# Mask after SiLU for three of five score blocks, other fillers at the start, and a new order around the last state products

## The edit

Of each group's three score blocks only the second still gets its mask through TensorE. The first block (two heads, 128x512) is multiplied by a 0/1 tile after SiLU on VectorE, the third (last keys, 128x256) on GpSimd; the value products wait for both. The 0/1 tile `keep` and the term `masked` are made on GpSimd, the first half's early in the scans, the second half's after them, and the mask's loads are issued behind the 2 MB `soft` pack. At the start 12 fillers stand in place of 10, 6 in place of 1 before the wait for the inner weights, and the second half's transposes follow the first half's tap rows. The first product of the last state pair moves from VectorE to GpSimd. The query splits of the first half stand up to a step earlier, the projection of the mixer's second half comes ahead of the first scores, and GpSimd's clearing of two tiles follows the first masks.

```diff
-WARM_START, WARM_ROWS, WARM_COPY, WARM_NORM, WARM_GATHER = 10, 1, 2, 9, 4
+WARM_START, WARM_INNER, WARM_COPY, WARM_NORM, WARM_GATHER = 12, 6, 2, 9, 4
...
+        def mask_part(n, i, eng, ops):
+
+            b = n // G
+            heads = 2 if i < 2 else 1
+            eng.wait_ge(s["keep_ready"], b + 1)
+            eng.wait_ge(s["xa_ready"], 3 * n + i + 1)
+            part = weights[n % 3][:, 2 * i:2 * i + heads, :]
+            ops.tensor_tensor(part, part, keep[:, i // 2, b:b + 1, :].to_broadcast([P, heads, S]),
+                              ALU.mult).then_inc(s["xm_ready%d" % (i == 2)], 1)
...
-                if pk == "mixer":
+                if pk == "soft":
                     sp.dma_start(mask_i[:, 0, :, :], mask_d).then_inc(s["ld_mask"], 16)
...
# GpSimd: mask_terms
-                nc.gpsimd.tensor_scalar(masked[:, :, b, :], mask_i[:, :, b, :], 0.0, MASKED_SCORE, ALU.is_equal,
+                nc.gpsimd.tensor_scalar(keep[:, :, b, :], mask_i[:, :, b, :], 0.0, 0.0, ALU.is_equal,
+                                        ALU.is_equal).then_inc(s["keep_ready"], 1)
+                nc.gpsimd.tensor_scalar(masked[:, b, :], mask_i[:, 0, b, :], 0.0, MASKED_SCORE, ALU.is_equal,
                                         ALU.mult).then_inc(s["masked_ready"], 1)
...
# GpSimd: weigh and the last products
-                pool.wait_ge(s["h_ready"], 2 * p + 2)
+                pool.wait_ge(s["h_ready"], 2 * p + (2 if p + 2 < NB * PAIRS else 1))
...
+            def end_weigh():
+
+                pool.wait_ge(s["h_ready"], 2 * NB * PAIRS - 1)
+                pool.wait_ge(s["c_ready"], NB * PAIRS)
+                pool.wait_ge(s["y_added"], NB * PAIRS - 2)
+                nc.gpsimd.tensor_tensor(hc[:, 1, 0], hst[:, NS - 2], cbc[:, 1, 0:1, :].to_broadcast([P, DH, S]),
+                                        ALU.mult).then_inc(s["end_hc_ready0"], 1)
...
             for p in range(NB * PAIRS - 1):
+                if p == PAIRS + 5:
+                    less_high_queries()
+                if p == PAIRS + 6:
+                    low_queries()
                 weigh(p)
+                if p == 1:
+                    mask_terms(0)
...
-                if p == PAIRS + 1:
-                    mask_terms(0)
...
-                if p == PAIRS + 3:
-                    mask_terms(1)
-                if p == PAIRS + 5:
-                    less_high_queries()
-                if p == PAIRS + 6:
-                    low_queries()
+            end_weigh()
             norm(1, 1)
+            pool.wait_ge(s["xn_ready"], at_ln(1, 1))
+            mask_part(0, 2, pool, nc.gpsimd)
+            mask_part(1, 2, pool, nc.gpsimd)
+            mask_part(2, 2, pool, nc.gpsimd)
             nc.gpsimd.memset(tails[:, :, :, KR:32], 0.0).then_inc(s["pads_zeroed"], 1)
             nc.gpsimd.memset(vaug[:, :, :, :], 0.0).then_inc(s["zeroed"], 1)
...
+            mask_part(3, 2, pool, nc.gpsimd)
+            mask_terms(1)
             norm(2, 0)
+            for g in range(G):
+                mask_part(G + g, 2, pool, nc.gpsimd)
...
# VectorE
             moments(0, 0)
+            scaled(0, 0)
             moments(0, 1)
-            scaled(0, 0)
             scaled(0, 1)
...
-            for k in range(2):
-                v.tensor_tensor(hc[:, 1, k], hst[:, NS - 2 + k], cbc[:, 1, k:k + 1, :].to_broadcast([P, DH, S]),
-                                ALU.mult).then_inc(s["last_hc_ready"], 1)
+            v.tensor_tensor(hc[:, 1, 1], hst[:, NS - 1], cbc[:, 1, 1:2, :].to_broadcast([P, DH, S]),
+                            ALU.mult).then_inc(s["end_hc_ready1"], 1)
             gated(1)
...
             scaled(1, 1)
+            mask_part(0, 0, dve, v)
+            mask_part(1, 0, dve, v)
+            mask_part(2, 0, dve, v)
             outputs(0, 0)
             split_queries(1)
+            mask_part(3, 0, dve, v)
             outputs(0, 1)
...
             choose(2, 0)
+            mask_part(G, 0, dve, v)
             weigh_half(2, 0, 0, 0)
+            mask_part(G + 1, 0, dve, v)
+            weigh_half(2, 0, 0, 1)
+            mask_part(G + 2, 0, dve, v)
             outputs(1, 0)
-            weigh_half(2, 0, 0, 1)
+            mask_part(G + 3, 0, dve, v)
...
# ScalarE: the high and middle parts of the first half's queries now ahead of rows_c, the middle part a step earlier
...
# TensorE
             norm(0, 0)
-            norm(0, 1)
-            keep_warm(WARM_ROWS, 0)
+            keep_warm(WARM_INNER, 0)
             pe.wait_ge(s["ld_inner"], 16)
...
             tap_rows(0)
+            norm(0, 1)
             convolved(0)
...
-                if p == PAIRS + 5:
-                    silu_queries(0)
...
                 if p >= 1:
                     gather(p - 1)
+                if p == PAIRS + 4:
+                    silu_queries(0)
...
# TensorE: scores
-                    n = 2 if i < 2 else 1
-                    mm(ps[:, bank, 0:n * S].rearrange("p (j t) -> p j t", j=n), identb[:, :],
-                       masked[:, i // 2, b:b + 1, :].to_broadcast([P, n, S]), stop=False, skip_group_check=True)
+                    if i == 1:
+                        mm(ps[:, bank, :].rearrange("p (j t) -> p j t", j=2), identb[:, :],
+                           masked[:, b:b + 1, :].to_broadcast([P, 2, S]), stop=False, skip_group_check=True)
...
# TensorE: values
                 pe.wait_ge(s["xa_ready"], 3 * (n + 1))
+                pe.wait_ge(s["xm_ready0"], n + 1)
+                pe.wait_ge(s["xm_ready1"], n + 1)
...
             gather(NB * PAIRS - 1)
+            project(1)
             scores(0, 0)
-            project(1)
             scores(0, 1)
             scores(0, 2)
```

More of the change, by code:

```diff
@@ L183, in build @@
         valid = sb("valid_tile", [P, TILES])
-        masked = sb("masked", [P, 2, NB, S], BF16)
+        masked = sb("masked", [P, NB, S], BF16)
+        keep = sb("keep", [P, 2, NB, S], BF16)
         identb = sb("identb", [P, P], BF16)
@@ L290, in build @@
             ssm_psum dt_psum part_hi parts_ready relu_ready exp_ready soft_ready small_ready log_ready lr_ready du_ready delta_ready
-            b_psum c_psum da_ready c_ready dbu_ready h_ready hc_ready first_hc_ready last_hc_ready y_added
-            edge_decays edges_ready edge_added yg_ready mix_out masked_ready identb_ready
+            b_psum c_psum da_ready c_ready dbu_ready h_ready hc_ready first_hc_ready end_hc_ready0 end_hc_ready1 y_added
+            edge_decays edges_ready edge_added yg_ready mix_out masked_ready keep_ready xm_ready0 xm_ready1 identb_ready
             xk_full xk_high xk_rest xk_middle xk_low xk_slots xq_full xq_high xq_rest xq_middle xq_low xq_slots0 xq_slots1
@@ L496, in weigh @@
                     for k in range(2):
+                        pool.wait_ge(s["h_ready"], 2 * p + k + 1)
                         nc.gpsimd.tensor_tensor(hc[:, p % 2, k], hst[:, 2 * i + k],
@@ L1230, in _ @@
                     edge_decays()
+                if p == PAIRS + 5:
+                    act.wait_ge(s["xq_psum"], 1)
+                    for to, signal in ((qparts[:, 0, 0, :], "xq_high"), (q_rest[:, 0], "xq_full")):
+                        a.activation(to, ps[:, SILU_Q_BANK[0], 0:S], ACT.Identity, bias=xa["bq"]).then_inc(s[signal], 1)
+                if p == PAIRS + 6:
+                    act.wait_ge(s["xq_rest"], 1)
+                    a.copy(qparts[:, 0, 1, :], q_rest[:, 0]).then_inc(s["xq_middle"], 1)
                 rows_c(p)
@@ L1514, in gather @@
                     else:
-                        pe.wait_ge(s["last_hc_ready"], k + 1)
+                        pe.wait_ge(s["end_hc_ready%d" % k], 1)
                     ins = mm(ps[:, Y_BANK[p // PAIRS], :], ident, hc[:, p % 2, k].rearrange("p a t -> p (a t)"),
@@ L1637, in scores @@
                             ins = mm(ps[:, bank, half_cols(k)], kz[:, h % 2, h // 2, :], q_slots[:, b, h // 2, :],
-                                     start=False, skip_group_check=True)
+                                     start=i == 0, skip_group_check=True)
                     else:
@@ L1642, in scores @@
                             ins = mm(ps[64 * k:64 * k + 64, bank, 0:S], kz_last[:, hp].rearrange("p j k -> p (j k)"),
-                                     q_slots[:, b, hp, :], start=False, skip_group_check=True)
+                                     q_slots[:, b, hp, :], skip_group_check=True)
                     ins.then_inc(s["xs_psum"], 1)
```

## The computation

```python
# mixer: h = exp(delta*A)*h + delta*B*u, per channel and state (16 states), y = sum over states of h*C
x = x + mixer(layernorm(x))
# masked SiLU attention, 16 heads of 8 features, 154 keys
scores = einsum('bhqd,bhkd->bhqk', q, k) * HEAD_DIM ** -0.5
scores = where(mask == 0, -1e9, scores)
attn = silu(scores)                        # 0 where the mask is 0
x = x + einsum('bhqk,bhkd->bhqd', attn, v) @ Wo.T
```

## Baseline

| | |
|---|---|
| time, median of 3 runs | 193.27 us (192.64 to 193.63) |
| profiled execution, own time | 193.06 us |
| its span, slowest core (all cores) | 191.2 us (187.2 to 191.2) |
| mean granted TensorE clock of the cores | 0.968 to 0.981 |
| busy in the span: TensorE, VectorE, ScalarE, GpSimd | 164.3, 124.0, 108.5, 68.7 us |
| share of the chain that ended last: TensorE, VectorE, ScalarE, GpSimd | 42%, 24%, 11%, 8% |
| identity matmuls of the mask (L1406, ps<-masked,identb) | 24, 8.9 us busy |
| SiLU of scores (L1305), 128x512 and 128x256 | median 0.592 us, shortest 0.384 us |
| making the mask terms (L482, GpSimd) | 2, 1.94 us each |

### Its profile

The page is one execution under the profiler, slowest core; times in us unless marked ns, Lnnn a source line. Parts: engine busy times, 40 slices in busy tenths (PEclk is TensorE's granted clock), DMA queues, the critical chain, the costliest instruction groups (busy, mean ns, idle before and its releaser), DMA issues.

```text
span 191.2 us, 2792 instructions; the slowest of 8 cores (187.2 to 191.2 us)
## 1 busy us (share of the span) xinstructions
PE 164.3 (86%) x923; PEld 97.2 (51%) x929; DVE 124.0 (65%) x275; ACT 108.5 (57%) x282; POOL 68.7 (36%) x72
## 2 busy tenths in 40 slices
PE   7799556798698979997969889989899998889992
PEld 2368422235355745542533744465357795346940
DVE  4557999999999999994344342437971015356345
ACT  3129996967867769895629466206745340148200
POOL 2111237749987988881230010002431000108010
PEclk9999988999999999999988999999999999999999
DMA  5899950000000000012002200000000000000000
GB/s 83 239 345 324 336 187 0 2 3 9 16 15 16 13 5 0 14 29 69 0 0 60 55 0 3 0 0 0 3 2 0 0 3 0 0 3 0 0 2 14
DMA packets 6894, 8.85 MB, mean 46 GB/s; under 512 B 2912, under 2 KB 5728, under 8 KB 6624
## 3 DMA queue, kind: packets, MB, share of 16 engines
q1 hardware_dynamic: 6880, 8.68, 15.4%
HBM read 7.24 MB, written 0.07 MB: 38 GB/s over the span
## 4 chain that ended last, share of the span: by engine, by line
PE 42%; DVE 24%; ACT 11%; issue 11%; POOL 8%; DMA 2%; POOLq 0%; SPq 0%; DVEq 0%; ACTq 0%
PE ps L1406 40%; DVE hst L743 8%; POOL hc L501 4%; ACT ps L1160 3%; DVE xn L606 2%; DMA x_res<-x 2%; PE ps L1414 1%; DVE dbu L728 1%; ACT hst L1293 1%; DVE relu_u L877 1%; DVE stat L591 1%; POOL att L356 1%; POOL rstd L409 1%; POOL masked L482 1%; DVE hc L958 1%
## 5 line engine op out<-in xcount | busy, mean ns | idle before, releaser
L501 POOL TENSOR_TENSOR hc<-hst,cbc 128x1024 f32<-128x1024 f32 x14 | 33.0, 2359 | 12.3 <-DVE hst L743 12.3
L409 POOL TENSOR_TENSOR rstd<-veps,mhalf 128x2 f32<-128x2 f32 x10 | 7.0, 704 | 79.5 <-DVE veps L601 79.5
L1406 PE MATMUL ps<-hc,w_first 128*128 128x512 f32 x64 | 31.5, 612 | 3.6 <-POOL hc L501 3.5
L1160 ACT ACTIVATE ps<-delta,acol 128x256 f32<-128x256 f32 x64 | 27.0, 471 | 4.4 <-DVE hst L743 4.3
L728 DVE TENSOR_TENSOR dbu<-du,ps 128x1024 f32<-128x1024 f32 x16 | 19.4, 1218 | 1.0
L743 DVE TENSOR_TENSOR_SCAN hst<-ps,hst,dbu 128x512 f32<-128x512 f32 x16 | 19.6, 1269 | 0.3 <-ACT ps L1160 0.3
L743 DVE TENSOR_TENSOR_SCAN hst<-ps,dbu 128x512 f32<-128x512 f32 x16 | 19.0, 1211 | 0.0
L1406 PEld LDWEIGHTS ps<-hc,w_first 128*128 128x128 f32 x64 | 11.1, 193 | 15.4 <-issue 7.9
L1406 PE MATMUL ps<-parts 128*128 128x512 bf16 x57 | 16.6, 428 | 1.7 <-DVE parts L614 1.2
L1406 PE MATMUL ps<-parts,pickb 128*128 128x256 bf16 x64 | 11.3, 283 | 5.5 <-ACT cbc L1173 5.5
L1305 ACT ACTIVATE att<-ps 128x512 f32<-128x512 f32 (+1 forms) x18 | 8.3, 526 | 6.8 <-PE ps L1406 6.8
(11 more groups left out here) (229 smaller groups left out, 335.7 us busy)
## 6 DMA issues: line engine op xcount, KB each, us to landing
w_soft<-pack_soft SPq DMA_DIRECT2D x1, 2060.0 KB, 16.5
w_xatt<-pack_xatt SPq DMA_DIRECT2D x1, 1041.0 KB, 10.4
q_slots<-qparts SPq DMA_DIRECT2D x16, 64.0 KB, 2.6
w_linatt<-pack_linatt SPq DMA_DIRECT2D x1, 897.0 KB, 18.6
w_moe<-pack_moe SPq DMA_DIRECT2D x1, 588.0 KB, 17.1
w_moe<-pack_moe SPq DMA_DIRECT2D x1, 580.0 KB, 19.3
w_mixer<-pack_mixer SPq DMA_DIRECT2D x1, 552.0 KB, 7.5
w_inner<-pack_inner SPq DMA_DIRECT2D x1, 512.0 KB, 5.3
```

Source lines behind the costliest of these rows:

```text
L409: nc.gpsimd.tensor_tensor(rstd[:, b, :], veps[:, b, :], mhalf[:, :], ALU.pow).then_inc(s["rstd_ready"], 1)
L501: nc.gpsimd.tensor_tensor(hc[:, p % 2], hst[:, 2 * i:2 * i + 2], cbc[:, p % 2].rearrange("p k (o t) -> p k o t", o=1) .to_broadcast([P, 2, ...
L1160: ins = a.activation(ps[:, DA_BANK[k], dh * S + dh:(dh + 1) * S], delta[:, b, dh, dh:S], ACT.Exp, scale=acol[:, dh, n:n + 1])
L1406: return nc.tensor.matmul(out, lhsT, rhs, start=start, stop=stop, **kw)
```

## Timing with the edit

The kernel now needs 1.5% less time.

| | before | changed |
|---|---|---|
| time, median | 193.27 us (192.64 to 193.63) | 190.28 us (190.18 to 190.44) |
| ratio to the kernel before, 95% interval | | 0.9851 (0.9825 to 0.9878) |
| profiled execution, span of the slowest core | 191.2 us | 188.6 us |
| busy: TensorE, VectorE, ScalarE, GpSimd | 164.3, 124.0, 108.5, 68.7 us | 161.4, 129.3, 108.3, 80.3 us |

What follows compares the result with a forecast made beforehand. Three stretches were taken to set the time where the change acts: start -1.6 us, middle -3.7 us, second half -1.3 us, sum -6.6 us. With 0.9 us taken off for late masks: 187.6 us, range 185.0 to 190.9 us.

Steps and rivals of the forecast that it cites:

- The start: Before the first convolution: more fillers and moved transposes bring TensorE's fast pace earlier; 1.7 us come off, term -1.6 us.
- The feared way to the slower side: Fillers never reach the fast pace, costing up to 1.4 us, and TensorE's low clock stays longer: 194.5 us; slower 0.03.
- The scans: Between the start and the gated product: not among the three stretches said to set the time; no term given.
- The projection: Middle, after the gated product: placed ahead of scores that waited for query transfers, it saves 1.8 us.
- The shorter `xn` and the clock: Middle: normalised tile 0.6 for 1.98 us, counted 0.7 us; TensorE's reduced clock removed, worth 1.6 us, counted 1.0.
- The 0.9 us taken off for masks that come late to their value products: Allowance against the summed gain, for masks reaching their value products late: 0.9 us.
- The second half: From 112 to 127 us, TensorE busy: four groups each lose 768 mask columns, about 0.33 us each; term -1.3 us.
- The last product split: Middle: the last product, split between GpSimd and VectorE, gives perhaps 0.2 us.

## Review

### Why the gain was half of what was forecast

**What the change gained, and what it gave back.** The rows of core 2, the slowest in both profiled executions, can be cut at the gated products (one closes the scans of each half) and at the additions to the residual behind them. The start, up to the first scan products, became 1.86 us shorter, the way from the second gated product to the mixer's addition 1.78 us, the second half of the attention 1.31 us and the stretch between the gated products 0.37 us: 5.3 us in all. But 2.6 us were given back, 1.66 us in the scans and 0.95 us in the first half of the attention, and that is the main cause of the small outcome: at both places work that the change puts on GpSimd ran into VectorE's. With the first half's mask terms moved out of the early scans the kernel took 189.08 us, 1.3 us less by the ratios to the kernel before. With GpSimd's four masks of that half back on TensorE as well, and the terms apart, it took 186.06 us where the kernel before took 193.06 us on the same chip: 7.0 us gained.

**The start: right.** The prediction had the fast pace reach the first convolution by seven more fillers, for 1.6 us. The convolution fell from 3.62 to 1.96 us, and core 2 reached its first scan products 1.86 us earlier. Over the eight cores the mean gain is 1.2 us, since three of them had a convolution of 2.00 to 2.66 us already. With the old 10 and 1 fillers for 12 and 6 and all else changed the kernel took 192.8 us, 1.9 us more by the ratios, and the mean start was 21.73 us for 20.24 us: it is the fillers that bring this gain. The feared way to the slower side, fillers that never reach the fast pace, did not come. The Trainium skill (TensorE: Matmul & The Clock Gate, What's actually happening) says that the throttled clock is the default and that activity releases it; the runs agree: with the old fillers the slowest core's TensorE was busy 0.62 us in 4 us, the granted clock then was 0.50 (the low level, 1.2 GHz), and the convolution took 3.55 us.

**The scans: the step that failed.** The sum took the stretch between the start and the last products as unchanged, as if 1.6 us gained ahead of it would come out at its end. It put at nothing, without a reason, the two mask operations (1.96 and 1.08 us) that the change makes on GpSimd after its second product of the scans. They pushed GpSimd's third product over the VectorE operation `series`, which took 2.32 us for 0.67 us, on all eight cores, in a stretch where VectorE is busy 41.24 of 42.26 us. With the mask operations moved back behind the tenth product, `series` took 0.67 us again and the time fell by 1.2 us. So most of the start's gain was gone at the second gated product, which started at 88.61 us for 89.18 us.

**The projection: right in size, but not by the order.** The prediction saw that the projection stood behind scores that waited for the query transfers, and gave 1.8 us to its place ahead of them. The mixer's addition did come 1.78 us sooner after the gated product. But put back behind the first scores it came only 0.03 us later, since the changed kernel issues the transfers 1.8 to 4.4 us earlier (the last at 83.3 us for 87.7 us), so that they no longer hold up the scores. The prediction had no part in its reasoning for the earlier transfers; what the new order alone would have gained was not run. The time with the projection put back was 191.12 us, 0.4 us more by the ratios, which is not clear of noise; its traces show the low clock on all eight cores in the stretch behind.

**The shorter `xn` and the clock: the wrong sign.** The prediction had 0.7 us for the normalised tile `xn` and 1.0 us for a TensorE clock that stays up in the first half of the attention. `xn` did fall from 1.98 to 0.60 us. But GpSimd's first mask waited behind VectorE's and took 2.25 us, TensorE idled 1.58 us for it where it had idled 1.78 us for `xn`, and on the four slowest cores the clock fell again (on core 2 to a mean of 0.70 over 5 us, for 0.67 before). It had fallen on four cores before too, so the 1.0 us did not come. The stretch grew from 15.35 to 16.30 us on core 2, and from 13.78 to 15.16 us on cores whose clock stayed up in both kernels. With all masks of the first half on TensorE, as before the change, it took 13.24 us: 0.5 us under 13.78 us, which is all that the shorter `xn` and the new order can have given. The 0.9 us taken off for masks that come late to their value products was the right worry with too small a price: without GpSimd's masks the stretch took 13.14 us, 2.0 us less than the 15.16 us with them. The prediction held back 0.6 us of the clock's worth for masks and query splits queued on VectorE; that was the wrong queue, since VectorE's four masks stayed in the kernel of 186.06 us.

**The second half: right.** 1.3 us were forecast for 768 fewer mask columns in each of four groups; the stretch fell from 18.89 to 17.58 us, 1.31 us. There TensorE is what limits (busy 15.77 of the 17 us from 107 to 124 us), and the trace has the masks of VectorE and GpSimd in time that those engines had to spare. No run took the second half's masks back, so this rests on the traces alone; the stretch took 17.58 us in every kernel that kept them.

**The last product split: not shown.** 0.2 us were forecast for splitting the last state product between GpSimd and VectorE. The stretch between the gated products fell by 0.37 us, which also holds mask terms that left GpSimd there; no run took the two apart.

**What the two collisions have in common.** An elementwise operation of one engine was issued while the other's ran and ended only behind it. That the overlap costs the time is shown by the runs that took it away; what lies under it no run can show. The Trainium skill (SBUF — State Buffer, SBUF: two separate sides) says that VectorE and GpSimd share one port pair as an exclusive lock, that a VectorE operation with two SBUF inputs takes it against a GpSimd operation that reads SBUF, and that the second to start is blocked until the first is done. The scans' trace agrees: `series` reads `du` and `expu`, was issued 1.77 us before the end of GpSimd's product and took 1.65 us more than its usual 0.67 us. In the attention GpSimd was the one that waited, and longer than for the first operation: its mask was issued at 93.48 us beside a VectorE mask that ended at 94.00 us, and ended at 95.73 us, behind the third one in the row (95.21 us).

### What to carry to other kernels

Before work is given to GpSimd, look at what VectorE runs at that moment and after it: the price is less GpSimd's own time than a product shifted onto a VectorE operation with two SBUF inputs, or a short operation that waits behind a row of them. In the second half, where both engines had gaps, the stretch became 1.3 us shorter with GpSimd's masks in it; in the first half, where VectorE had three in a row, they cost 2.0 us of their stretch. Time gained early is worth what is left of it at the next stage that all engines pass; compare such points between the two traces before any cause is named, and on more than one core, since the granted clock alone moved one of these stretches by 1.6 us.

### What the runs showed of the hardware that was not expected

- GpSimd's 128x256 mask multiplication took 0.66 us at its shortest and 2.25 us beside three VectorE multiplications in a row. It did not get in between the first of them and the next.
- A fast TensorE pace reached in the fillers can be lost again before the first large work: with 10 fillers in 3.66 us (one more, behind the transposes, took 0.38 us, against 0.63 us at the slow pace in the kernel before) and TensorE busy 0.62 us of the next 4 us, the convolution took 3.55 us at a granted clock of 0.50.
- Four cores of the changed kernel had the clock fall in the attention and four had it stay up, with the same instructions and a TensorE gap of the same kind: 16.26 to 16.47 us against 15.16 us for the stretch. With the mask terms late it stayed up on all eight, with the projection put back it fell on all eight. What decides between them was not tried.
- The granted clock moved whole stretches on single cores while the other cores ran the same instructions without it: 1.7 us in the scans on one core (42.32 us for 40.6 us, mean clock 0.53 from 41 to 44 us), and 1.5 us at the end of the span on four cores of another run (clock 0.81 on core 0 from 170 us on).
